# Two graph layers: mixing the messages per edge before the one-hot matrix sums them

## The diff under test

In both layers the message keeps 256 features per edge: the product `w_sv * xs_e` is no longer spread over the three vector components. TensorE transposes the message in two blocks (`transposes_msg`), ScalarE copies it to SBUF (`copy_msgT`), TensorE multiplies it per edge by the output weights (`mixed`, 224 columns in layer 0 and 192 in layer 1, in two spans), and ScalarE copies the result (`copy_z`). VectorE multiplies the 32 common columns by the three harmonics and adds them to the vector columns (`add_common`). Then `sums` takes `sel` as the stationary matrix and sums 192 or 160 mixed columns into the output rows. `spread` and `copy_agg` go, and so does the 128x384 product on VectorE in layer 0.

```diff
+class Message:
+
+
+
+    def __init__(self, first):
+        self.outw = SW if first else MUL0
+        self.cols = self.outw + MUL1 + VEC
+        if first:
+            self.ss, self.vv, self.sv, self.vs = 0, MUL0, SW, SW + MUL0
+            self.scalar, self.common, self.vector = 0, self.outw, self.outw + MUL1
+            self.spans = [(0, self.outw + MUL1), (self.outw, self.cols)]
+        else:
+            self.sv, self.ss, self.vv, self.vs = 0, MUL0, 2 * MUL0, 2 * MUL0 + MUL1
+            self.common, self.scalar, self.vector = 0, MUL1, MUL1 + self.outw
+            self.spans = [(0, MUL1 + self.outw), (MUL1, self.cols)]
...
-    sums_ps = [agg_ps, agg_ps if first else hT_ps]
+    msgT_ps = [mid_ps[:, 0, :], mid_ps[:, 0, :] if first else hT_ps[:, 0, :]]
+    z_ps = [bank[:, 0:PAIR * lay.cols].rearrange("p (j c) -> p j c", j=PAIR)
+            for bank in (mid_ps[:, 1, :], mid_ps[:, 1, :] if first else hT_ps[:, 1, :])]
...
-                    hold(dve, spread_ready, t.freed(1))
-                dve.tensor_tensor(pw[:, 0:b, :], x_s, wt[:, :, W_SV:W_VV], ALU.mult).then_inc(pw_ready, 1)
+                hold(dve, msgT_done, t.freed(2))
+                dve.tensor_tensor(msg[:, t.half, 0:b, lay.sv:lay.sv + MUL0], x_s, wt[:, :, W_SV:W_VV], ALU.mult)
                 dve.tensor_tensor(qv[:, 0:b, :, :], x_v, e1.to_broadcast([P, b, 3, MUL1]), ALU.mult).then_inc(qv_ready, 1)
-                hold(dve, agg_done, t.freed(2))
-                if first:
-                    dve.wait_ge(pw_ready, t.n + 1)
-                    dve.tensor_tensor(msg[:, t.half, 0:b, 1:4, 0:MUL0], pw[:, 0:b, :].unsqueeze(2).to_broadcast([P, b, 3, MUL0]),
-                                      e1.to_broadcast([P, b, 3, MUL0]), ALU.mult)
                 dve.wait_ge(qv_ready, t.n + 1)
                 dve.tensor_tensor(tv[:, 0, 0:b, :], qv[:, 0:b, 0, :], qv[:, 0:b, 1, :], ALU.add).then_inc(tv_ready, 1)
...
+            def add_common(t):
+
+                b = t.tiles
+                z = z_sb[:, t.half, 0:b, :]
+                vectors = z[:, :, lay.vector:lay.vector + VEC].rearrange("p j (c m) -> p j c m", c=3)
+                dve.wait_ge(z_copied, t.n + 1)
+                dve.tensor_tensor(zv[:, 0:b, :, :], z[:, :, lay.common:lay.common + MUL1].unsqueeze(2).to_broadcast([P, b, 3, MUL1]),
+                                  harmonics(t)[:, :, 1:4].unsqueeze(3).to_broadcast([P, b, 3, MUL1]), ALU.mult).then_inc(zv_ready, 1)
+                dve.wait_ge(zv_ready, t.n + 1)
+                dve.tensor_tensor(vectors, vectors, zv[:, 0:b, :, :], ALU.add).then_inc(z_ready, 1)
...
                 if t := T(3):
                     messages(t)
+                if t := T(4):
                     one_hot(t)
                 if (t := T(0)) and first:
                     edge_h(t)
+                if t := T(4):
+                    add_common(t)
                 if (t := T(5)) and not first:
...
-            def spread(t, j):
-
-                act.wait_ge(pw_ready, t.n + 1)
-                hold(act, agg_done, t.freed(2))
-                for c in range(3):
-                    ins = act.activation(msg[:, t.half, j, 1 + c, 0:MUL0], pw[:, j, :], ACT.Copy, scale=harmonics(t)[:, j, 1 + c:2 + c])
-                if j == t.tiles - 1:
-                    ins.then_inc(spread_ready, 1)
-
-            def copy_agg(t):
-                b = t.tiles
-                if t.serial:
-                    act.wait_ge(agg_closed, t.m - (NB - 1))
-                else:
-                    act.wait_ge(agg_done, t.n + 1)
-                hold(act, out_done, t.freed_m(2))
-                act.copy(aggT[:, t.half, 0:b, :, :], sums_ps[t.half][:, 0:b, 0:BLOCKS * NT].rearrange("p j (k n) -> p j k n", k=BLOCKS)
-                         ).then_inc(aggT_copied, 1)
+            def copy_msgT(t):
+                b = t.tiles
+                act.wait_ge(msgT_done, t.n + 1)
+                hold(act, z_done, t.freed(2))
+                act.copy(msgT[:, t.half, 0:b, :], msgT_ps[t.half].rearrange("p (j f) -> p j f", j=PAIR)[:, 0:b, :]).then_inc(msgT_copied, 1)
+
+            def copy_z(t):
+                b = t.tiles
+                act.wait_ge(z_done, t.n + 1)
+                hold(act, sums_done, t.freed(2))
+                act.copy(z_sb[:, t.half, 0:b, 0:lay.cols], z_ps[t.half][:, 0:b, :]).then_inc(z_copied, 1)
...
+                if (t := T(4)) and first:
+                    copy_z(t)
                 if t := T(2):
                     copy_xw(t)
+                if (t := T(4)) and not first:
+                    copy_z(t)
...
-            def sums(t, tiles):
-
-                flat = msg[:, :, :, :, :].rearrange("p h j c m -> p h j (c m)")
-                if tiles[0] == 0:
-                    pe.wait_ge(msg_ready, t.n + 1)
-                    if not first:
-                        pe.wait_ge(spread_ready, t.n + 1)
-                    pe.wait_ge(sel_ready, t.n + 1)
-                    if not t.serial:
-                        hold(pe, aggT_copied, t.freed_m(deep))
-                for j in tiles:
+            def transposes_msg(t):
+
+                pe.wait_ge(msg_ready, t.n + 1)
+                hold(pe, msgT_copied, t.freed(deep))
+                for j in range(t.tiles):
                     for k in range(BLOCKS):
-                        ins = pe.matmul(sums_ps[t.half][:, j, k * NT:(k + 1) * NT], flat[:, t.half, j, k * P:(k + 1) * P], sel[:, t.half, j, :],
-                                        start=not t.serial, stop=not t.serial, skip_group_check=t.serial)
-                if tiles[-1] == t.tiles - 1:
-                    ins.then_inc(agg_done, 1)
-
-            def outputs(t):
-
-                pe.wait_ge(aggT_copied, t.m + 1)
-                hold(pe, rows_ready, t.freed_m(deep))
-                if first:
-                    hold(pe, ev_ready, t.m * PAIR if t.serial else (t.n - 3) * PAIR)
+                        at = j * FEAT + k * P
+                        ins = pe.transpose(msgT_ps[t.half][:, at:at + P], msg[:, t.half, j, k * P:(k + 1) * P], ident[:, :])
+                ins.then_inc(msgT_done, 1)
+
+            def mixed(t):
+
+                pe.wait_ge(msgT_copied, t.n + 1)
+                hold(pe, z_copied, t.freed(deep))
+                for j in range(t.tiles):
+                    for k, (c0, c1) in enumerate(lay.spans):
+                        fresh = k == 0 and j == 0
+                        ins = pe.matmul(z_ps[t.half][:, j, c0:c1], msgT[:, t.half, j, k * P:(k + 1) * P], w[f"out{k}_"][:, :],
+                                        start=fresh, stop=True, skip_group_check=not fresh)
+                ins.then_inc(z_done, 1)
+
+            def sums(t):
+
+                pe.wait_ge(z_ready, t.n + 1)
+                pe.wait_ge(sel_ready, t.n + 1)
+                if not t.serial:
+                    hold(pe, rows_read, t.freed_m(deep))
+                    if first:
+                        hold(pe, ev_ready, (t.n - 3) * PAIR)
                 rows = rows_ps[0 if first else t.half]
                 for j in range(t.tiles):
-                    for k, (c0, c1) in enumerate(out_cols(outw)):
-                        fresh = k == 0 and (first or j == 0)
-                        ins = pe.matmul(rows[0:NT, j, c0:c1], aggT[:, t.half, j, k, :], w[f"out{k}_"][:, :],
-                                        start=fresh, stop=True, skip_group_check=not fresh)
-                if first:
-                    for c, (c0, c1) in enumerate(((0, SW), (SW, SW + MUL0), (SW + MUL0, 2 * SW))):
-                        n0 = node_cols(c)
-                        for j in range(t.tiles):
-                            r = tile_rows(j)
-                            ins = pe.matmul(rows[0:NT, j, c0:c1], hT[r, t.slot, n0:n0 + NT], w["sc"][r, c0:c1],
-                                            start=False, stop=True, skip_group_check=True)
+                    fresh = not t.serial and (first or j == 0)
+                    if first:
+                        to = rows[0:NT, j, 0:2 * SW].rearrange("p (s c) -> p s c", s=2)
+                        z = z_sb[:, t.half, j, :].rearrange("p (s c) -> p s c", s=2)[:, :, 0:SW]
+                    else:
+                        to = rows[0:NT, j, :]
+                        z = z_sb[:, t.half, j, lay.scalar:lay.cols]
+                    ins = pe.matmul(to, sel[:, t.half, j, :], z, start=fresh, stop=not t.serial, skip_group_check=not fresh)
+                ins.then_inc(sums_done, 1)
+
+            def self_connection(t):
+
+                rows = rows_ps[0]
+                for c, (c0, c1) in enumerate(((0, SW), (SW, SW + MUL0), (SW + MUL0, 2 * SW))):
+                    n0 = node_cols(c)
+                    for j in range(t.tiles):
+                        r = tile_rows(j)
+                        ins = pe.matmul(rows[0:NT, j, c0:c1], hT[r, t.slot, n0:n0 + NT], w["sc"][r, c0:c1],
+                                        start=False, stop=True, skip_group_check=True)
                 ins.then_inc(out_done, 1)
...
```

(127 more changed lines are left out.)

## The program it belongs to

```
w = silu(edge_embed @ fc_w1 + fc_b1) @ fc_w2 + fc_b2        # per edge: w_ss, w_sv, w_vs, w_vv
m0_a = w_ss * xs_e * sh0[:, None]                           # 64 scalars
m0_b = w_vv * einsum('emc,ec->em', xv_e, sh1) / sqrt(3)     # 32 scalars
m1_a = (w_sv * xs_e)[:, :, None] * sh1[:, None, :]          # 64 x 3
m1_b = w_vs[:, :, None] * xv_e * sh0[:, None, None]         # 32 x 3
agg = segment_sum([m0_a, m0_b, m1_a, m1_b], dst, n)         # 384 features per node
out_s = agg_s @ W2_s + s @ Wsc_s                            # 96 columns
out_v = einsum('nmc,mk->nkc', agg_v, W2_v) + v @ Wsc_v      # 32 x 3 columns
x = x + h + concat([silu(out_s[:, :64]), out_v * silu(out_s[:, 64:96])])
```

## The kernel as it stood

| | |
|---|---|
| time, median of 3 runs | 2287.73 us (2285.31 to 2295.54) |
| span of the profiled execution | 2339.1 us |
| TensorE matmul busy | 2162.9 us, 92% |
| TensorE weight load busy | 2039.8 us, 87% |
| VectorE busy | 1909.4 us, 82% |
| ScalarE busy | 1924.4 us, 82% |
| GpSimd busy | 1710.8 us, 73% |

### Its profile

How to read it: one execution, slowest core, us unless ns; L and a number is a source line. 1 busy time by engine, 2 the same in 40 slices (tenths; PEclk the granted TensorE clock), 3 DMA queues, 4 the chain that set the end, 5 groups by cost and what they waited for, 6 DMA issues and landing times. The chain is left out here.

```text
span 2339.1 us, 79209 instructions
## 1 busy us (share of the span) xinstructions
PE 2162.9 (92%) x22003; PEld 2039.8 (87%) x22004; DVE 1909.4 (82%) x8636; ACT 1924.4 (82%) x5167; POOL 1710.8 (73%) x2130
## 2 busy tenths in 40 slices
PE   0889998989999999999999999949999999999997
PEld 0788988889989999889999999839999999999996
DVE  6877898879889899988888888727888888777785
ACT  2677888778888889878989989728899999888885
POOL 4866787668878878777777777418888888777772
PEclk9998999999999999999999999959999999999998
DMA  5465556745444454444444445217777777777773
GB/s 159 88 153 144 140 134 189 192 115 134 128 128 126 128 130 132 120 124 133 128 133 133 131 127 136 92 52 198 203 204 201 202 204 202 197 191 192 192 191 101
DMA packets 459460, 351.31 MB, mean 150 GB/s; under 512 B 188108, under 2 KB 431550, under 8 KB 459022
## 3 DMA queue, kind: packets, MB, share of 16 engines
q1 hardware_dynamic: 345247, 142.42, 24.3%
q0 software_dynamic: 57872, 136.60, 23.5%
q10 hardware_dynamic: 55904, 67.22, 8.3%
HBM read 199.00 MB, written 151.77 MB: 150 GB/s over the span
## 5 line engine op out<-in xcount | busy, mean ns | idle before, releaser
L1628 PE MATMUL out_ps<-w_out,aggT 128*128 128x128 f32 (+1 forms) x4932 | 602.5, 272 | 19.9 <-issue 13.7
L1628 PEld LDWEIGHTS out_ps<-w_out,aggT 128*128 128x128 f32 x4932 | 589.0, 193 | 23.9 <-issue 18.5
L1063 POOL DMA_INDIRECT xg<-in_x,win x411 | 479.5, 1167 | 141.9 <-issue 120.9
L1063 POOL DMA_INDIRECT xg<-table,from_row x411 | 423.7, 1031 | 189.0 <-issue 131.8
L1613 PE MATMUL agg_ps<-sel,msg 128*128 128x128 f32 x3708 | 522.4, 282 | 14.9 <-DVE msg L1239 9.2
L1613 PEld LDWEIGHTS agg_ps<-sel,msg 128*128 128x128 f32 x3708 | 461.5, 194 | 20.0 <-DVE msg L1239 10.6
L1444 ACT ACTIVATE msg<-pw,win 128x64 f32<-128x64 f32 x1233 | 343.7, 358 | 3.9 <-DVE pw L1220 3.9
L1455 ACT COPY aggT<-agg_ps 128x768 f32<-128x768 f32 (+1 forms) x310 | 247.9, 800 | 77.7 <-PE agg_ps L1613 35.6
L1085 POOL TENSOR_SCALAR ve<-mv 128x2 f32<-128x2 f32 x206 | 73.7, 358 | 227.0 <-DVE mv L1280 200.3
L1410 ACT ACTIVATE hn<-xn,nmr,rs 128x192 f32<-128x192 f32 x411 | 201.4, 541 | 43.1 <-DVE nmr L1171 42.4
L1076 POOL TENSOR_TENSOR rs<-ve,neghalf 128x4 f32<-128x4 f32 x206 | 221.1, 1073 | 17.2
(11 more groups left out here) (195 smaller groups left out, 5192.1 us busy)
## 6 DMA issues: line engine op xcount, KB each, us to landing
base_tab<-kept ACTq DMA_DIRECT2D x205, 320.0 KB
kept<-base_tab POOLq DMA_DIRECT2D x205, 320.0 KB
xn<-in_x SPq DMA_DIRECT2D x411, 80.5 KB, 1.8
table<-kept SPq DMA_DIRECT2D x410, 80.0 KB
out<-kept SPq DMA_DIRECT2D x410, 80.0 KB
ee_sb<-ee_parts SPq DMA_DIRECT2D x411, 22.5 KB, 1.7
ee_parts<-part SPq DMA_DIRECT2D x45, 196.0 KB
ee_sb<-ee_parts SPq DMA_DIRECT2D x411, 18.0 KB
```

Source lines behind the costliest of these rows:

```text
L1063: pool.indirect_dma_start(out=xg[:, t.slot, j, 0:D], out_offset=None, in_=edge_rows, in_offset=bass.IndirectOffsetOnAxis(ap=at, axis=0)).t ...
L1628: ins = pe.matmul(rows[0:NT, j, c0:c1], aggT[:, t.half, j, k, :], w[f"out{k}_"][:, :], start=fresh, stop=True, skip_group_check=not fresh)
```

## A guess before measuring

The prediction took TensorE to bound both layers before the change, with VectorE taking back part of its saving. From 2288 us, less 80 in layer 0 and plus 40 in layer 1, it forecast 2248 us, range 2180 to 2315.

## On the chip

The edit cost 4.1% of the run time.

The change makes the kernel slower: 2381.84 us, median of four runs (2373.52 to 2392.39), against 2286.78 us of the kernel before (2285.31 to 2295.54). The ratio is 1.0406, with a 95% interval of 1.0367 to 1.0445. That is 95 us more, where 40 us less had been forecast.

The account below looks back on a forecast made before the run.

Parts of the forecast that it names:

- layer 0 was to gain 80 us: Layer 0: the turn was to take 6.75 us instead of 7.13, -80 us in all.
- TensorE's saving: Both layers, TensorE: 24 records removed for about 2.7 us, new ones added for about 2.0, gaining 0.65 us a turn.
- layer 0 is an even trade for VectorE: Layer 0, VectorE: two operations on 128x192, about 0.36 us each, replace one 128x384 product at equal cost.
- Layer 1 at 3.80 us a turn: Layer 1: the turn was to go from 3.60 us to 3.80, taken from 3.65 to 3.85.
- ring and VectorE's work: Layer 1: engines waiting in a circle, and VectorE's 2.95 us plus 0.7 more, both came to 3.65 to 3.85 us.
- The price of 40 us: Layer 1: the longer turn was to add 40 us to the kernel's time.

## Looking back

### Why the prediction was wrong

**The main cause** of the 95 us is layer 1, and in it the two operations on VectorE that spread and add the common columns. With layer 1 alone changed the kernel took 2356.91 us against 2293.19, 64 us more, and its turn went from 3.50 to 3.81 us (0.31 x 205 turns = 64 us). Without the two operations the median turn was 3.07 us and the mean 3.39. With TensorE's sums put behind the mixing, so that it no longer waited for the two operations of the turn just mixed, the turn was 3.65. So about 0.16 us of the 0.31 are a ring of engines that wait for one another (mixing on TensorE, copy on ScalarE, two operations on VectorE, sums and the next edges' weights on TensorE, mixing). The other 0.15 come with VectorE's own work: once the ring was cut it was busy 95% of the time, and the waits that the profile lists for it add up to 0.2 us in 550.

**The step that failed: layer 0 was to gain 80 us.** The forecast took TensorE's work for what bounds every turn of this layer, and let the turn fall from a mean of 7.13 us to 6.75. But 7.13 is a mean over a stretch with many long turns, most of them among the first 60, and the change did not remove them: the same stretch of 1300 us holds 182 turns before and 181 after. The usual turn of layer 0 before the change is 6.65 us, already below the 6.75 that was forecast after it. With layer 0 alone changed the kernel took 2316.95 us, 24 more than before, and the usual turn went to 6.72.

**TensorE's saving was sized at 0.65 us a turn in either layer.** In layer 1 without VectorE's operations 3.50 - 3.07 = 0.43 us of it showed in the median turn, and 0.11 in the mean, as GpSimd's issuing of DMAs then held the turn. In layer 0 two of the new groups are dearer than taken: four sums of 192 columns take 0.82 us where 0.17 each had been taken, and eight mixing records 1.09 us where 0.11 each had been. In one turn the records taken out had taken 2.93 us and the new ones took 2.51, so TensorE's work became 0.42 us shorter. This met two limits that were not in the sum. The first is TensorE's wait for ScalarE's scaled copy ahead of the product that makes the radial weights, 0.23 us in one turn. The second is ScalarE's queue, which had little slack and in which a store's issue holds the copy of the mixed columns for another 0.44 us. The forecast counted ScalarE's busy time, which leaves that issue out. With that product issued behind the sums, so that the wait was gone, the turn was 6.65 us; with the store alone issued by SyncE it stayed at 6.72; both together brought 6.42. So 0.23 us against the 6.65 before showed once both holds were gone, and VectorE was then busy 96% of the time. That all of it is TensorE's saving is argued, as the kernel before was not run with the two edits.

**That layer 0 is an even trade for VectorE** was nearly right: over the last 84 of its 205 turns its busy time goes from 6.06 to 6.29 us a turn, and ScalarE's from 6.03 to 6.12.

**Layer 1 at 3.80 us a turn** was right in mechanism and in size: ring and VectorE's work were both named at 3.65 to 3.85, and 3.81 was measured. The price of 40 us was too small, as it was counted from a mean of 3.60 us in the trace of the kernel before; the usual turn there is 3.50, and so is the mean of the same layer in the kernel with layer 0 alone changed, which makes 64.

**What stays open.** The first 120 turns of layer 0 took 848.6 us with layer 0 as before and 862.1 to 875.5 in the three runs whose layer 0 was the changed one and nothing else. This looks like the larger part of layer 0's loss, and no run isolated it. Its size is uncertain: in the profile of the kernel before, which as a whole took some 50 us more than its timed runs, the same turns took 868.4 us. The granted clock from 50 to 500 us was 0.95 in the first, 0.96 in that profile and 0.91 in the kernel after; whether that is cause or consequence was not tried.

### What to carry to other kernels

Take the turn of a pipeline from the usual distance of one turn to the next in the trace, not from a stretch divided by its turns: here the mean was 7.13 us and the usual turn 6.65, the difference was larger than the gain that was hoped for, and the long turns stayed after the change. When work is moved from the bounding engine through others and back to it, add up the ring that this closes, and see whether the engine's in-order queue can put other work between the parts; moving one call behind another was worth 29 us here. Before counting on a faster bounding engine, look for the next floors: an engine's issue of DMAs need not be in its busy time. Here ScalarE's store held it 0.44 us a turn outside its busy time, and GpSimd's issuing took 3.27 us a turn at the least, close below the 3.50 us of the kernel before. So even without VectorE's two operations layer 1 came out at a mean of 3.39 us, 0.11 below before.

### What the runs showed of the hardware

- The issue of a store of 320 KB by ScalarE took 0.54 us of its sequencer, and the engine was idle 0.45 us ahead of its next copy.
- Four f32 summing records of 192 columns behind one another took 0.205 us each in layer 0, and four of 160 columns in layer 1 (2055.99 - 2055.34) / 4 = 0.16.
- Two gathers and one load issued by GpSimd took it 3.27 us at the least and 3.39 on average in the run without VectorE's two operations in layer 1; of one such stretch of 3.41 us the profile counts 2.79 as busy.
